# Softmax of a mixture-of-experts block: one global maximum and scans, or two rounds with running sums on TensorE

### What does this kernel compute?

```python
# x: (4, 1024, 128); E = 16 experts, H = 64, top 8
n = layernorm(x)
s = tanh(n @ W1.T + b1) @ W2.T + b2          # one score per token
e = exp(s - max(s, axis=tokens))
context = cumsum(e * n, axis=tokens) / cumsum(e, axis=tokens)
x = x + context
xf = layernorm(x)
scores = sigmoid(l2norm(xf) @ l2norm(gate_w).T)      # top 8 of 16, normalised
y = sum over experts of combine * ((silu(xf @ w_gate) * (xf @ w_up)) @ w_down)
return x + y + (silu(xf @ sw_gate) * (xf @ sw_up)) @ sw_down
```

### What was edited?

The weights are made in two rounds. The first takes the maximum of the other half alone and weighs it; the second takes the maximum over both halves and weighs the own tiles. `fall` is the factor between the two maxima, and it rescales the prefix and the sum of the other half. The running sums are no longer scanned. TensorE multiplies each weighted own tile with the triangular matrix `upto`, which gives the running sums inside the tile; three matmuls with spread weights give the sums of the earlier tiles, each added into the columns of all later tiles; and a matmul with the identity adds the spread prefix to every row. The two turns and the long scans go. The scaled tiles are split between DVE (0 and 1) and ScalarE (2 and 3). Some filler matmuls, one conversion on ScalarE (`dn_hi`) and one subtraction on GpSimd (`gate_up_low(4)`) are left out or stand at another place.

In the diff, XW_ACT is (2, 3); DVE's loop skips these only.

```diff
-WARM_START, WARM_TOP, WARM_WEIGHT, WARM_DEN, WARM_NUM, WARM_ATT, WARM_NORM = 14, 2, 4, 2, 1, 2, 2
+WARM_START, WARM_TOP, WARM_WEIGHT, WARM_NUM, WARM_ATT, WARM_NORM = 14, 2, 1, 1, 2, 1
+
+XW_ACT = (2, 3)
...
-        ps_score = bank[0][:].rearrange("p (t r) -> p t r", t=2 * TILES)
-        ps_top, ps_prefix, ps_den = bank[1], bank[2], bank[3]
-        ps_xwt = bank[4:6]
-        ps_num = bank[6:8]
+        ps_score = [bank[i][:, 0:TILES * REPEAT].rearrange("p (t r) -> p t r", t=TILES) for i in range(2)]
+        ps_top = [bank[2], bank[4]]
+        ps_prefix, ps_sums, ps_den, ps_gwt = bank[3], bank[4], bank[5], bank[3]
+        ps_num = [bank[6], bank[7], bank[2], bank[1]]
...
-            act.wait_ge(s["neg_top_set"], 1)
-            nc.scalar.activation(weight[:], ps_score[:, :, 0], ACT.Exp, bias=weight_bias[:, 0:1],
-                                 scale=-1.0).then_inc(s["weight_set"], 1)
+            def weigh(half):
+
+                act.wait_ge(s["neg_top_set"], half + 1)
+                nc.scalar.activation(weight[:, half * TILES:(half + 1) * TILES], ps_score[half][:, :, 0], ACT.Exp,
+                                     bias=weight_bias[:, half:half + 1], scale=-1.0).then_inc(s["weight_set"], 1)
+
+            weigh(0)
+            weigh(1)
+            nc.scalar.activation(fall[:], weight_bias[:, 0:1], ACT.Exp, bias=weight_bias[:, 1:2],
+                                 scale=-1.0).then_inc(s["fall_set"], 1)
+            act.wait_ge(s["weight_set"], 2)
+            for t in XW_ACT:
+                nc.scalar.activation(xw[:, t, :], xn[:, TILES + t, :], ACT.Identity,
+                                     scale=weight[:, TILES + t:TILES + t + 1]).then_inc(s["xw_act"], 1)
...
-            for k in range(2, GU_PARTS + 1):
+            for k in (GU_PARTS, 2, 3):
...
+            act.wait_ge(s["dn_in"], 16)
+            nc.scalar.copy(dn_hi[:], dn[:]).then_inc(s["dn_hi_set"], 1)
...
-            pool.wait_ge(s["xw_set"], 2)
-            for c in range(1, 5):
+            pool.wait_ge(s["xw_dve"], 2)
+            for c in range(1, 4):
...
+            gate_up_low(4)
...
+            def bias_of(half):
+                dve.wait_ge(s["top_ps"], half + 1)
+                nc.vector.tensor_reduce(neg_top[:, half:half + 1], ps_top[half][:, 0:P], AX.X,
+                                        ALU.min).then_inc(s["neg_top_dve"], 1)
+                dve.wait_ge(s["neg_top_dve"], half + 1)
+                nc.vector.tensor_scalar(weight_bias[:, half:half + 1], neg_top[:, half:half + 1], b2_col, b2_col,
+                                        ALU.subtract, ALU.add).then_inc(s["neg_top_set"], 1)
+
             dve.wait_ge(s["score_ps"], 1)
-            nc.vector.tensor_reduce(low_row[:], ps_score[:, :, 0], AX.X, ALU.min).then_inc(s["low_set"], 1)
-
-            dve.wait_ge(s["top_ps"], 1)
-            nc.vector.tensor_reduce(neg_top[:], ps_top[:, 0:P], AX.X, ALU.min).then_inc(s["neg_top_dve"], 1)
-            dve.wait_ge(s["neg_top_dve"], 1)
-            nc.vector.tensor_scalar(weight_bias[:], neg_top[:], b2_col, b2_col, ALU.subtract,
-                                    ALU.add).then_inc(s["neg_top_set"], 1)
+            nc.vector.tensor_reduce(low_other[:], ps_score[0][:, :, 0], AX.X, ALU.min).then_inc(s["low_set"], 1)
+            bias_of(0)
+            dve.wait_ge(s["score_ps"], 2)
+            dve.wait_ge(s["low_set"], 1)
+            nc.vector.tensor_tensor_scan(low_all[:], low_other[:, 0:1].broadcast_to([P, TILES]), ps_score[1][:, :, 0], low_other[:, 0:1],
+                                         ALU.min, ALU.min).then_inc(s["low_set"], 1)
+            bias_of(1)
             dve.wait_ge(s["weight_set"], 1)
-            for p in range(2):
-                own = slice(TILES + p * PIECE_TILES, TILES + (p + 1) * PIECE_TILES)
-                nc.vector.tensor_tensor(xw[:, tiles_of(p), :], xn[:, own, :],
-                                        weight[:, own].unsqueeze(2).broadcast_to([P, PIECE_TILES, D]),
-                                        ALU.mult).then_inc(s["xw_set"], 1)
-
-
-            nc.vector.tensor_scalar(run_sum[:, 0:TILES], weight[:, 0:TILES], flag_col, None,
-                                    ALU.mult).then_inc(s["sums_dve"], 1)
-            nc.vector.tensor_copy(run_sum[:, TILES:2 * TILES], weight[:, TILES:2 * TILES]).then_inc(s["sums_dve"], 1)
-            dve.wait_ge(s["sums_dve"], 1)
-            nc.vector.tensor_reduce(before[:, 0:1], run_sum[:, 0:TILES], AX.X, ALU.add).then_inc(s["sums_dve"], 1)
+            nc.vector.tensor_reduce(sum_other[:], weight[:, 0:TILES], AX.X, ALU.add).then_inc(s["sum_other_set"], 1)
+
+            dve.wait_ge(s["weight_set"], 2)
+            for t in range(TILES):
+                if t not in XW_ACT:
+                    nc.vector.tensor_scalar(xw[:, t, :], xn[:, TILES + t, :], weight[:, TILES + t:TILES + t + 1], None,
+                                            ALU.mult).then_inc(s["xw_dve"], 1)
+
+
+            dve.wait_ge(s["fall_set"], 1)
+            dve.wait_ge(s["sum_other_set"], 1)
+            nc.vector.tensor_scalar(before[:, 0:1], sum_other[:], fall[:, 0:1], flag_col, ALU.mult,
+                                    ALU.mult).then_inc(s["before_dve"], 1)
             dve.wait_ge(s["prefix_ps"], 1)
-            nc.vector.tensor_scalar(prefix[:], ps_prefix[:, 0:1], flag_col, None, ALU.mult).then_inc(s["prefix_set"], 1)
-            dve.wait_ge(s["sums_dve"], 3)
-            nc.vector.tensor_tensor_scan(before[:, 1:TILES], run_sum[:, TILES:2 * TILES - 1],
+            nc.vector.tensor_scalar(prefix[:, 0:1], ps_prefix[:, 0:1], fall[:, 0:1], flag_col, ALU.mult,
+                                    ALU.mult).then_inc(s["prefix_set"], 1)
+            dve.wait_ge(s["before_dve"], 1)
+            nc.vector.tensor_tensor_scan(before[:, 1:TILES], weight[:, TILES:2 * TILES - 1],
                                          zeros[:, 0:TILES - 1], before[:, 0:1], ALU.add,
-                                         ALU.add).then_inc(s["sums_set"], 1)
-
-
-            for p in range(2):
-                dve.wait_ge(s["xwt_ps"], p + 1)
-                if p:
-                    dve.wait_ge(s["num_set"], p)
-                else:
-                    dve.wait_ge(s["prefix_set"], 1)
-                start = num_t[:, p * PW - 1:p * PW] if p else prefix[:, 0:1]
-                nc.vector.tensor_tensor_scan(num_t[:, piece(p)], zeros[:], ps_xwt[p][:, 0:PW], start, ALU.add,
-                                             ALU.add).then_inc(s["num_set"], 1)
-                if p == 0:
-                    dve.wait_ge(s["den_ps"], 1)
-                    nc.vector.reciprocal(inv_den[:], ps_den[:, 0:TILES]).then_inc(s["inv_den_set"], 1)
+                                         ALU.add).then_inc(s["before_set"], 1)
+            dve.wait_ge(s["sums_ps"], 1)
+            dve.wait_ge(s["prefix_set"], 1)
+            nc.vector.tensor_scalar(prefix[:, 1:TILES], ps_sums[:, 0:3 * SUM_W:SUM_W], prefix[:, 0:1], None,
+                                    ALU.add).then_inc(s["prefix_set"], 1)
+            dve.wait_ge(s["den_ps"], 1)
+            nc.vector.reciprocal(inv_den[:], ps_den[:, 0:TILES]).then_inc(s["inv_den_set"], 1)
             dve.wait_ge(s["inv_den_set"], 1)
 
 
             def attend(t):
+                dve.wait_ge(s["num_ps"], t + 1)
...
-                    last = mm(ps_score[:, t, :], hid[:, tile(t)], neg_w2[:].broadcast_to([P, REPEAT]), start=t == 0,
-                              stop=t == 2 * TILES - 1)
+                    last = mm(ps_score[t // TILES][:, t % TILES, :], hid[:, tile(t)],
+                              neg_w2[:].broadcast_to([P, REPEAT]), start=t % TILES == 0, stop=t % TILES == TILES - 1)
                 return last
+
+            def top(half, low):
+
+                pe.wait_ge(s["low_set"], half + 1)
+                mm(ps_top[half][:, 0:P], low.broadcast_to([P, P]), ident[:], start=True,
+                   stop=True).then_inc(s["top_ps"], 1)
...
-            score(1)
+            score(1).then_inc(s["score_ps"], 1)
             hidden(3)
             score(2)
+            top(0, low_other[:, 0:1])
             score(3).then_inc(s["score_ps"], 1)
-            keep_warm(WARM_TOP, 4)
-
-            pe.wait_ge(s["low_set"], 1)
-            mm(ps_top[:, 0:P], low_row[:, 0:1].broadcast_to([P, P]), ident[:], start=True, stop=True).then_inc(s["top_ps"], 1)
-            keep_warm(WARM_WEIGHT, 4)
+            keep_warm(WARM_TOP, 5)
+            top(1, low_all[:, TILES - 1:TILES])
 
 
             pe.wait_ge(s["weight_set"], 1)
             for t in range(TILES):
-                last = mm(ps_prefix[:, 0:P], xn[:, t, :], weight[:, t:t + 1].broadcast_to([P, P]), start=t == 0, stop=t == TILES - 1)
+                last = mm(ps_prefix[:, 0:P], xn[:, t, :], weight[:, t:t + 1].broadcast_to([P, P]), start=t == 0,
+                          stop=t == TILES - 1)
             last.then_inc(s["prefix_ps"], 1)
-            for p in range(2):
```

(97 more changed lines are left out.)

### Where does the old version spend its time?

One profiled execution on the slowest core, in us unless ns is written; L12 is line 12 of the kernel. 1 busy time (PEld: TensorE's weight loads), 2 busy tenths in 40 slices (PEclk: granted clock), 3 DMA queues, 4 the chain that ended last, 5 costly groups with the idle time before them and its releaser, 6 DMA issues.

```text
span 45.5 us, 730 instructions; the slowest of 8 cores (44.7 to 45.5 us)
## 1 busy us (share of the span) xinstructions
PE 40.2 (88%) x229; PEld 30.6 (67%) x229; DVE 29.5 (65%) x102; ACT 22.3 (49%) x45; POOL 27.5 (61%) x36
## 2 busy tenths in 40 slices
PE   0999997998999899978999999999999999999400
PEld 0332364996739768718998788778888989899200
DVE  2309898940149899997349999899933955575300
ACT  0066407866019999224029389087805949143100
POOL 4963946094001996752920089999999999990000
PEclk9999999999999999999999999999999999999999
DMA  0199599997200000000000000000000000000060
GB/s 0 38 310 164 113 353 210 292 291 269 100 4 0 0 0 0 22 0 0 0 0 0 0 0 0 0 0 0 0 0 0 0 0 0 14 0 0 5 218 7
DMA packets 1667, 2.74 MB, mean 60 GB/s; under 512 B 336, under 2 KB 1248, under 8 KB 1664
## 3 DMA queue, kind: packets, MB, share of 16 engines
q1 hardware_dynamic: 1056, 2.29, 18.0%
q10 hardware_dynamic: 608, 0.40, 2.7%
HBM read 2.44 MB, written 0.26 MB: 59 GB/s over the span
## 4 chain that ended last, share of the span: by engine, by line
PE 76%; DVE 10%; ACT 3%; issue 2%; POOL 2%
PE bank L630 13%; PE bank L745 9%; PE bank L741 9%; PE bank L742 9%; PE bank L647 5%; PE bank L814 5%; PE bank L788 4%; PE bank L810 4%; PE bank L811 4%; PE bank L653 3%; PE bank L682 3%; DVE att L490 2%; DVE bn L384 2%; POOL rstd L350 2%; PE bank L639 1%
## 5 line engine op out<-in xcount | busy, mean ns | idle before, releaser
L630 PE MATMUL bank<-warm 128*128 128x512 bf16 x29 | 9.9, 478 | 1.1 <-DVE warm L378 1.1
L372 POOL TENSOR_TENSOR h_lo<-hfull,h_hi 128x512 fp32r<-128x512 f32 x7 | 8.9, 1298 | 0.1
L338 POOL TENSOR_TENSOR gu_lo<-gu,gu_hi 128x256 fp32r<-128x256 f32 (+1 forms) x9 | 6.1, 701 | 3.9 <-DVE xw L456 3.9
L741 PE MATMUL bank<-xft_hi,gu_hi 128*128 128x512 f32 (+1 forms) x20 | 7.4, 373 | 0.0
L742 PE MATMUL bank<-xft_hi,gu_lo 128*128 128x512 f32 (+1 forms) x20 | 7.1, 360 | 0.0
L745 PE MATMUL bank<-xft_lo,gu_hi 128*128 128x512 f32 (+1 forms) x20 | 7.0, 365 | 0.0
L630 PEld LDWEIGHTS bank<-warm 128*128 128x128 bf16 x29 | 3.4, 124 | 4.6 <-issue 3.0
L276 ACT ACTIVATE silu<-bank 128x512 f32<-128x512 f32 x8 | 4.8, 595 | 3.1 <-PE bank L745 3.0
L553 DVE TENSOR_TENSOR hfull<-prod,bank 128x512 f32<-128x512 f32 x7 | 4.7, 683 | 2.2 <-PE bank L788 2.2
L280 ACT CAST h_hi<-hfull 128x512 fp32r<-128x512 f32 x7 | 4.2, 618 | 2.0 <-DVE hfull L553 1.9
L548 DVE TENSOR_TENSOR prod<-silu,bank 128x512 f32<-128x512 f32 x7 | 4.8, 685 | 0.1
(11 more groups left out here) (122 smaller groups left out, 77.9 us busy)
## 6 DMA issues: line engine op xcount, KB each, us to landing
gu<-gate_up SPq DMA_DIRECT2D x1, 576.0 KB, 7.7
dn<-down_w SPq DMA_DIRECT2D x1, 576.0 KB, 8.6
gu<-gate_up SPq DMA_DIRECT2D x1, 512.0 KB, 5.0
xin<-x ACTq DMA_DIRECT2D x2, 128.0 KB, 3.1
xin<-x SPq DMA_DIRECT2D x2, 128.0 KB, 2.8
select_f<-pair_select SPq DMA_DIRECT2D x1, 128.0 KB, 8.5
out_t<-result_t ACTq DMA_DIRECT2D x1, 128.0 KB, 2.0
out_t<-result_t SPq DMA_DIRECT2D x1, 128.0 KB, 2.0
```

The lines of the kernel that those rows point to most:

```text
L338: nc.gpsimd.tensor_tensor(gu_lo[:, cols], gu[:, cols], word(gu_hi[:, cols]), ALU.subtract).then_inc(s["gu_lo_set"], 1)
L372: nc.gpsimd.tensor_tensor(h_lo[c][:], hfull[c][:], word(h_hi[c][:]), ALU.subtract).then_inc(s["h_lo_pool"], 1)
L630: mm(bank[free][:], warm[:], warm[:].unsqueeze(1).broadcast_to([P, TILES, P]), start=True, stop=True)
L741: mm(out_[:, tokens], gu_hi[:, cols], xft_hi[:, tokens], start=True, stop=False)
```

### How long did it take before?

| | |
|---|---|
| median of 3 runs | 47.85 us (47.69 to 47.87) |
| profiled execution: its time, its span on the slowest core | 47.49 us, 45.5 us |
| spans of the eight cores | 44.7 to 45.5 us |
| busy: PE, PEld, DVE, ACT, POOL | 40.2, 30.6, 29.5, 22.3, 27.5 us |
| chain that ended last, by engine | PE 76%, DVE 10%, ACT 3% |
| granted TensorE clock, mean of every core | 1.000 |

### What was expected?

One dependent chain, then TensorE almost to the end: own weights 13.95 us, TensorE's passes to 15.4, denominator 16.0, reciprocal 0.2, `att` near 16.25, some 0.55 us earlier, carried whole to the end. Predicted 47.3 us, range 46.7 to 47.9.

### Did it help?

Change in run time: -0.69%.

The changed kernel takes 47.4 us (median of 8 runs, 47.2 to 47.7) against 47.79 us for the kernel before (8 runs, 47.69 to 47.88). The ratio is 0.9931, with a 95% interval of 0.9904 to 0.9957: a gain of 0.33 us, between 0.21 and 0.46. The forecast was 47.3 us.

What follows compares the result with a forecast made beforehand.

Steps and rivals of the forecast that it cites:

- The gain at `att`: At the first residual sum: predicted to start near 16.25 us, some 0.55 us before the 16.82 of the kernel before.
- The own weights: In the softmax: first maximum's matmul and first bias come ahead, costing 0.3 us, so these weights end near 13.95 us.
- The two scaled tiles: On DVE behind the own weights: priced at 0.30 us each, 0.60 in the sum.
- TensorE's sums and products: Meanwhile on TensorE: six passes of sums and four of triangular products at 0.145 us each, 1.45 us, reaching 15.4.
- The three small operations of VectorE: Behind the scaled tiles: start of the denominator, first prefix and scan of four columns, about 0.22 us each, reaching 15.2.
- the reciprocal of the denominator: Last term ahead of `att`: 0.2 us after the denominator's matmuls end at 16.0 us, giving 16.25.
- ScalarE's extra operations: On ScalarE: they delay the table load and copies by about a microsecond, against 1.74 us of idle time there.
- a shift of `att` should reach the end whole: From `att` to the end: same DVE operations, then TensorE as chain almost to the end, so some 0.55 us arrives.
- the forecast's half a percent: Threshold on the kernel's time: faster by over 0.5% had chance 0.75, within 0.5% 0.15, slower by over 0.5% 0.10.
- The way to a slower kernel: Fourteen TensorE passes ahead of `att` at half clock add 2.0 us, about 49.3 us; slower by over 0.5% given 0.10.

### Why was the prediction right in its direction and missed a step?

**The gain at `att` was right, its sum partly by luck.** The forecast put `att`, the first residual sum, at 16.25 us on the core shown before, 5.44 us behind the last tanh of the hidden layer; it was 5.44, against 6.01 in the kernel before. The errors of the sum cancelled. The own weights were to come 0.3 us later, and came 0.05 later (2.92 us behind the last tanh against 2.87). The two scaled tiles (0.48 us, priced 0.60) and TensorE's sums and products (0.74 + 0.52 = 1.26 us, priced 1.45) were cheaper. The three small operations of VectorE were priced at 0.22 each; the last, a scan of three columns, took 0.54 us, because a subtraction of GpSimd had started 0.2 us ahead of it. With GpSimd told to start behind the scan, the scan took 0.21 us and `att` came 5.15 us behind the last tanh. One term was left out: the sum ended with the reciprocal of the denominator, 0.25 us from the denominator's end to `att`, but `att` also needs TensorE to add the prefix to the rows. Those products follow the denominator and took 0.34 us on the chain; the reciprocal was ready 0.23 us before `att`, which started 0.45 us behind the denominator. ScalarE's extra operations did delay its copies, by 0.8 us, and cost nothing there: 1.56 us of its idle time was left.

**The step that failed: "a shift of `att` should reach the end whole".** The forecast held TensorE to be the chain from the second layernorm almost to the end. Of the 0.57 us, 0.17 reached the last copy of the result (31.80 to 31.63 us behind the last tanh). The main cause of the small gain is on GpSimd and in the routing: the change also moves one GpSimd subtraction, `gate_up_low(4)`, behind the inverse norm, so that the next one runs exactly when VectorE wants to compute `half_logit`, half the experts' logits. That operation takes 0.59 us instead of 0.22, the routing loses 0.37 us of the 0.54 us that it had gained, and GpSimd's later subtractions, which start behind the routing, bring TensorE the first `h_lo` (the low part of a chunk's activations) only 0.18 us earlier than before. The last copy comes 19.0 us behind the start of `tanh_half`, their tanh (18.97 to 19.04), in every kernel traced here, so what delays the routing delays the end. It was so in the kernel before too: there TensorE's first product with `h_lo` starts 0.05 us behind the end of GpSimd's subtraction, with no idle time of the matmuls to show it. With only the moved subtraction put back, `half_logit` took 0.22 us, the last copy came at 31.29, so that 0.51 of the 0.57 us arrived, and the kernel ran at 0.9881 of the kernel before (0.9817 to 0.9946). With only that subtraction moved in the kernel before, `half_logit` took 0.48 us, the last copy came 0.25 us later, and the ratio was 1.0036 (0.9999 to 1.0073). By trace the cause is shown from both sides. The times agree but do not show it by themselves: the interval with the subtraction put back overlaps that of the changed kernel (0.9904 to 0.9957), and the one with it moved just reaches 1.

**What filled the gap.** The measured gain is 0.33 us by the ratio and 0.39 by the medians, more than the 0.17 of the trace. The longest span of a run has a median of 45.6 us over 8 runs of the changed kernel and 45.8 over 13 of the kernel before taken beside the experiments, which is the 0.2 us of the trace. The time that is not in any core's span, the run's time less its longest span, has a median of 1.80 us (1.77 to 1.90) against 2.01 (1.85 to 2.11). So another 0.2 us was won outside the spans, which no step of the forecast contains. It goes with the new softmax and not with the moved subtraction: its median is 1.72 to 1.84 us in the five other kernels with the new softmax, and 1.98 in the kernel before with only the subtraction moved. One thing in the traces goes with it: an instruction fetch of 8 KB begins 1.7 to 1.8 us behind the span's end in the last kernel named and in the kernel before (on the seven cores where it is recorded), and 0.9 to 1.0 us behind it in the changed kernel. That the fetch is the cause is not shown. The time 47.4 lies close to 47.3 partly by this luck, and the gain of 0.7% (0.4 to 1.0) clears the forecast's half a percent only just.

**The way to a slower kernel did not come.** The forecast named a fall of TensorE's granted clock to half in the thinner filler. In the profile of the changed kernel the clock stayed at 1.00 throughout on the core that ended last. On five others it fell to 0.95 between 4 and 7 us, ahead of the change, and stayed there to the end; their last copy came 31.60 to 31.64 us behind the last tanh, against 31.56 to 31.63 on the three at full clock.

**What stays open.** The changed kernel looks at the scores 1.3 to 1.7 us earlier than the kernel before looked at them, and the conversion of the first weights, which waits for their transfer, stands ahead of that look on VectorE. In the profile of the changed kernel no core lost time to it. With the subtraction put back two cores lost 0.66 and 1.2 us to it, and with GpSimd behind the scan three cores lost 0.4 to 0.8. How often that sets the slowest core is not settled: the runs with the conversion on ScalarE lost time elsewhere (a longer store, or a later power on GpSimd).

### What carries over to other kernels?

Follow a shortened chain past the point where one engine is busy all the time: here GpSimd's subtractions, tied to the routing, stood level with TensorE, and a routing held up by 0.37 us took most of the gain. When a change also moves work on GpSimd, look at which VectorE operations with two inputs in SBUF then start beside it: a 0.2 us operation took 0.54 and 0.59 us here, as long as GpSimd's still had to run. Operations with one tensor input were not safe either: with the first weights converted in one operation on ScalarE, two scaled tiles took 0.62 us instead of 0.48 beside a subtraction. And when an early look at data is put behind an older wait for a transfer, the slack of that wait shrinks by as much as the look moved.

### What did the runs show of the hardware that was not expected?

With more operations on ScalarE an instruction fetch comes earlier, and where it fell into the store of the result, the store was longer. The profile counts 45 operations on ScalarE in the kernel before, 49 in the changed one and 51 with two conversions moved there. The fetch, a packet of 8 KB on the queue q14, begins 1.7 to 1.8 us behind the end of the span with 45 operations and 0.9 to 1.3 us behind it with 49. With 51 it stood between or among the packets of the store's two halves, on all eight cores of both such kernels. The second half of 128 KB then took 1.9 to 3.0 us instead of 1.7 to 2.0; with the two operations merged away, 49 again, the fetch was behind the store again, which took 1.7 to 2.0 us. In these kernels the position of the fetch goes with the count; that the fetch itself is what lengthens the store is not shown apart, only that the two come and go together.
